# A mixture-of-experts stage with swapped matmul operands, eight buffers and a quarter of its weights loaded earlier

## What was changed

The expert stage goes from four buffers to eight and is written out for all 64 experts, without loops. The up products swap operands: the transposed rows are stationary and the weights of gate and up, 176 columns together, move. The result has tokens on the partitions, so silu(gate) x up is transposed by PE and copied by ScalarE (`hT`) before the down product, which moves back by one expert. The weights of every fourth expert (16 of 64, 4.2 MB) are no longer loaded in the stage; routing's SyncE loads them once the index store is issued, into memory that it shares with routing's early tiles.

```diff
-NX = 4
+NX = 8
+EVERY = 4
+NPRE = E0 // EVERY
+GW, DW = KC * 2 * I0, D
+
+class Ahead:
+    def __init__(self, space, more):
+        self.gu = space[:, 0:NPRE * GW].rearrange("p (n c g i) -> p n c g i", n=NPRE, c=KC, g=2)
+        self.dn = more[0:I0, 0:NPRE * DW].rearrange("p (n d) -> p n d", n=NPRE)
+        self.space, self.more = space, more
+
+    def load(self, sp, w, landed):
+        for n in range(NPRE):
+            sp.dma_start(self.gu[:, n], w["gu"][EVERY * n]).then_inc(landed, 16)
+            sp.dma_start(self.dn[:, n], w["dn"][EVERY * n]).then_inc(landed, 16)
+        sp.wait_ge(landed, 32 * NPRE)

 def routing(...):
-        xT = sb("xT", [P, KC, T])
+        front, back = Arena(ahead.space), Arena(ahead.more)
+        xT = back.take([P, KC, T], F32)
...
-        score = sb("score", [P, NT, E0])
-        sc = sb("sc", [P, NT, E0])
+        score = front.take([P, NT, E0], F32)
+        sc = front.take([P, NT, E0], F32)
...
             sp.dma_start(idx_out.rearrange("(t p) k -> p t k", p=P), idx[:]).then_inc(stored, 16)
+            sp.wait_ge(up_done, 4)
+            ahead.load(sp, w, ahead_in)

 def expert_steps(eng, step):
-    for e in range(NX):
+    for e in range(E0):
         step(expert(e))
-    with eng.Fori(1, E0 // NX - 1) as some:
-        for par in range(NX):
-            step(Tile(some, par, NX, E0))
-    for e in range(E0 - NX, E0):
-        step(expert(e))

 def experts(...):
         def _(sp):
             def load(e):
+                if e.par % EVERY == 0:
+                    return
...
         def _(pe):
             def up(e):
-                pe.wait_ge(gu_in[e.par], e.half * 16 + 16)
+                held = e.par % EVERY == 0
+                if not held:
+                    pe.wait_ge(gu_in[e.par], e.half * 16 + 16)
                 pe.wait_ge(xT_done, e.times(1, 1))
                 if e.after(2):
                     pe.wait_ge(h_done, e.times(1, -1))
-                for g in range(2):
-                    for c in range(KC):
-                        mm = pe.matmul(pg[e.par % 2][0:I0, g, :], gu[e.par][:, c, g, :], xT[e.par % 2][:, c, :],
-                                       start=(c == 0), stop=(c == KC - 1))
+                for c in range(KC):
+                    both = ahead.gu[:, e.t // EVERY, c] if held else gu[e.par][:, c]
+                    mm = pe.matmul(pg[e.par % 2][:].rearrange("p g i -> p (g i)"), xT[e.par % 2][:, c, :],
+                                   both.rearrange("p g i -> p (g i)"), start=(c == 0), stop=(c == KC - 1))
                 mm.then_inc(up_done, 1)
+            def turn_inner(e):
+                pe.wait_ge(h_done, e.times(1, 1))
+                if e.after(2):
+                    pe.wait_ge(hT_done, e.times(1, -1))
+                pe.transpose(ph[e.par % 2][:], h[e.par % 2][:], ident[:]).then_inc(h_turned, 1)
+
             def step(e):
                 if e.before(1):
                     turn(e.plus(1))
                 up(e)
+                if e.after(2):
+                    down(e.plus(-2))
                 if e.after(1):
-                    down(e.plus(-1))
+                    turn_inner(e.plus(-1))
...
         def _(act):
+            def turned_inner(e):
+                act.wait_ge(h_turned, e.times(1, 1))
+                if e.after(2):
+                    act.wait_ge(down_done, e.times(1, -1))
+                act.copy(hT[e.par % 2][:], ph[e.par % 2][:]).then_inc(hT_done, 1)
+
             def step(e):
                 if e.before(1):
                     rows(e.plus(1))
                 silu(e)
-                if e.after(2):
-                    store(e.plus(-2))
+                if e.after(1):
+                    turned_inner(e.plus(-1))
+                if e.after(3):
+                    store(e.plus(-3))
```

More of the change, by code:

```diff
@@ L863, in routing @@
 def routing(nc, gs, x1_all, xn2, c0, c1, ck, w, shared_out, idx_out, y_zero, slot_ids, slot, mine, wt, keysT, keysN,
-            aw, bp):
+            aw, bp, ahead):
     ctx = ExitStack()
@@ L896, in routing @@
         group = sb("group", [P, NT, G0])
-        gt = sb("gt", [P, NT, G0, G0])
-        eq = sb("eq", [P, NT, G0, G0])
+        gt = front.take([P, NT, G0 * G0], F32).rearrange("p t (a b) -> p t a b", a=G0)
+        eq = front.take([P, NT, G0 * G0], F32).rearrange("p t (a b) -> p t a b", a=G0)
         rank = sb("rank", [P, NT, G0])
         best = sb("best", [P, NT, K0])
-        gone = sb("gone", [P, NT, E0])
+        gone = front.take([P, NT, E0], F32)
         sel = sb("sel", [P, NT, E0])
@@ L932, in routing @@
         zeroed = gs("r_zeroed")
+        ahead_in = gs("r_ahead_in")
         block = ctx.enter_context(nc.Block())
@@ L1162, in expert_steps, with experts @@
 def expert_steps(eng, step):
-    for e in range(NX):
+    for e in range(E0):
         step(expert(e))
-    with eng.Fori(1, E0 // NX - 1) as some:
-        for par in range(NX):
-            step(Tile(some, par, NX, E0))
-    for e in range(E0 - NX, E0):
-        step(expert(e))
-def experts(nc, gs, xn2, w, c0, slot_ids, slot, mine, wt, wk, y_out, early):
+def experts(nc, gs, xn2, w, c0, slot_ids, slot, mine, wt, wk, y_out, early, ahead):
     ctx = ExitStack()
@@ L1183, in experts @@
         ident = c0["ident"]
-        gu = [sb(f"gu{i}", [P, KC, 2, I0]) for i in range(NX)]
-        dn = [sb(f"dn{i}", [I0, D]) for i in range(NX)]
+        gu = [None if i % EVERY == 0 else sb(f"gu{i}", [P, KC, 2, I0]) for i in range(NX)]
+        dn = [None if i % EVERY == 0 else sb(f"dn{i}", [I0, D]) for i in range(NX)]
         ids = [sb(f"ids{i}", [P, 1], U32) for i in range(NX)]
@@ L1188, in experts @@
         xT = [sb(f"xT{i}", [P, KC, P]) for i in range(2)]
-        sg = [sb(f"sg{i}", [I0, P]) for i in range(2)]
-        h = [sb(f"h{i}", [I0, P]) for i in range(2)]
+        sg = [sb(f"sg{i}", [P, I0]) for i in range(2)]
+        h = [sb(f"h{i}", [P, I0]) for i in range(2)]
+        hT = [sb(f"hT{i}", [I0, P]) for i in range(2)]
         y = [sb(f"y{i}", [P, D]) for i in range(NX)]
@@ L1193, in experts @@
         pt = [ps(f"pt{i}", [P, KC, P]) for i in range(2)]
-        pg = [ps(f"pg{i}", [P, 2, P]) for i in range(2)]
+        pg = [ps(f"pg{i}", [P, 2, I0]) for i in range(2)]
+        ph = [ps(f"ph{i}", [I0, P]) for i in range(2)]
         py = [ps(f"py{i}", [P, D]) for i in range(2)]
@@ L1205, in experts @@
         silu_done = gs("e_silu")
-        h_done = gs("e_h")
+        h_done, h_turned, hT_done = gs("e_h"), gs("e_h_turned"), gs("e_hT")
         down_done = gs("e_down")
@@ L1267, in up, with down @@
                     pe.wait_ge(h_done, e.times(1, -1))
-                for g in range(2):
-                    for c in range(KC):
-                        mm = pe.matmul(pg[e.par % 2][0:I0, g, :], gu[e.par][:, c, g, :], xT[e.par % 2][:, c, :],
-                                       start=(c == 0), stop=(c == KC - 1))
+                for c in range(KC):
+                    both = ahead.gu[:, e.t // EVERY, c] if held else gu[e.par][:, c]
+                    mm = pe.matmul(pg[e.par % 2][:].rearrange("p g i -> p (g i)"), xT[e.par % 2][:, c, :],
+                                   both.rearrange("p g i -> p (g i)"), start=(c == 0), stop=(c == KC - 1))
                 mm.then_inc(up_done, 1)
-            def down(e):
-                pe.wait_ge(dn_in[e.par], e.half * 16 + 16)
+            def turn_inner(e):
                 pe.wait_ge(h_done, e.times(1, 1))
                 if e.after(2):
+                    pe.wait_ge(hT_done, e.times(1, -1))
+                pe.transpose(ph[e.par % 2][:], h[e.par % 2][:], ident[:]).then_inc(h_turned, 1)
+            def down(e):
+                held = e.par % EVERY == 0
+                if not held:
+                    pe.wait_ge(dn_in[e.par], e.half * 16 + 16)
+                pe.wait_ge(hT_done, e.times(1, 1))
+                if e.after(2):
                     pe.wait_ge(y_done, e.times(1, -1))
-                pe.matmul(py[e.par % 2][:], h[e.par % 2][:], dn[e.par][:], start=True, stop=True).then_inc(down_done, 1)
+                pe.matmul(py[e.par % 2][:], hT[e.par % 2][:], ahead.dn[:, e.t // EVERY] if held else dn[e.par][:],
+                          start=True, stop=True).then_inc(down_done, 1)
             def step(e):
@@ L1284, in step @@
                 up(e)
+                if e.after(2):
+                    down(e.plus(-2))
                 if e.after(1):
-                    down(e.plus(-1))
+                    turn_inner(e.plus(-1))
             turn(expert(0))
             expert_steps(pe, step)
+            down(expert(E0 - 2))
+            turn_inner(expert(E0 - 1))
             down(expert(E0 - 1))
@@ L1303, in silu @@
                     act.wait_ge(h_done, e.times(1, -1))
-                act.activation(sg[e.par % 2][:], pg[e.par % 2][0:I0, 0, :], ACT.Silu).then_inc(silu_done, 1)
+                act.activation(sg[e.par % 2][:], pg[e.par % 2][:, 0, :], ACT.Silu).then_inc(silu_done, 1)
+            def turned_inner(e):
```

(30 more changed lines are left out.)

## The program it belongs to

```python
def _moe_experts(x, topk_idx, topk_w, w_gate, w_up, w_down):
    flat_e = topk_idx.reshape(-1)
    rows = jnp.repeat(jnp.arange(n), K)
    ...
    buf = jnp.zeros((E, CAP, H), x.dtype).at[flat_e, p].add(x[rows] * valid[:, None])
    g = jnp.einsum('ech,ehi->eci', buf, w_gate)
    u = jnp.einsum('ech,ehi->eci', buf, w_up)
    y = jnp.einsum('eci,eih->ech', jax.nn.silu(g) * u, w_down)
    y_tok = y[flat_e, p] * (topk_w.reshape(-1) * valid)[:, None]
    return jnp.zeros((n, H), x.dtype).at[rows].add(y_tok)
...
x = x + jnp.tanh(g_ffn[0]) * _L0_ffn_ref(_layernorm(x, axis=-1), ...)
```

## Where the time went without the edit

| What | Value |
|---|---|
| median of three runs | 1206.06 us (1204.51 to 1209.91) |
| profiled execution, its own time | 1204.67 us |
| its span | 1202.8 us |
| mean granted PE clock | 0.906 |
| index store of routing issued | 467.4 us |
| last one-hot matmul of the slot table | 493.4 us |
| first and last up matmul of the expert stage | 502.4 and 622.4 us |
| first index load of the second attention | 628.9 us |

### One profiled run, no edit

The page is one execution under the profiler, slowest core; times in us unless marked ns, Lnnn a source line. Parts: engine busy times, 40 slices in busy tenths (PEclk is TensorE's granted clock), DMA queues, the critical chain, the costliest instruction groups (busy, mean ns, idle before and its releaser), DMA issues. The chain is left out here.

```text
span 1202.8 us, 22508 instructions
## 1 busy us (share of the span) xinstructions
PE 986.5 (82%) x6744; PEld 620.2 (52%) x6744; DVE 701.7 (58%) x1581; ACT 457.6 (38%) x864; POOL 452.7 (38%) x591
## 2 busy tenths in 40 slices
PE   1588888888886778488862779999999598999998
PEld 1244444444435335377752557776677373375567
DVE  5477788878844865555555567777776434212210
ACT  1056666666664222133320335554554322201100
POOL 0645454545300101367738577777762100000000
PEclk9589999999997865699995889999999867999999
DMA  4601101010002022399983533444430000000001
GB/s 134 228 20 29 34 21 36 18 36 23 16 20 79 19 87 56 92 289 277 281 238 101 195 87 91 87 90 81 87 69 12 0 1 1 1 17 1 18 1 35
DMA packets 80395, 90.41 MB, mean 75 GB/s; under 512 B 20284, under 2 KB 73301, under 8 KB 79861
## 3 DMA queue, kind: packets, MB, share of 16 engines
q1 hardware_dynamic: 57493, 51.95, 13.8%
q0 software_dynamic: 9216, 25.18, 9.5%
q10 hardware_dynamic: 13632, 12.59, 3.1%
HBM read 67.85 MB, written 19.47 MB: 73 GB/s over the span
## 5 line engine op out<-in xcount | busy, mean ns | idle before, releaser
L714 DVE TENSOR_REDUCE a_top<-a_mx 128x2 f32<-128x512 f32 x256 | 170.3, 684 | 45.2 <-PE a_mx L480 43.5
L634 ACT ACTIVATE a_prob<-a_sc 128x512 f32<-128x512 f32 x256 | 151.5, 602 | 100.7 <-PE a_sc L489 100.1
L1881 POOL DMA_INDIRECT b_rows<-d_y,b_ix x128 | 134.8, 1053 | 52.6 <-issue 36.9
L489 PE MATMUL a_sc<-a_qkT 50*128 50x256 bf16 x512 | 95.6, 279 | 15.4 <-DVE a_top L714 13.1
L480 PE MATMUL a_mx<-a_qkT 48*128 48x256 bf16 x512 | 98.8, 286 | 10.8 <-DVE a_qkT L706 8.3
L2110 PE MATMUL f_ph<-f_xT,constants 128*128 128x512 f32 x208 | 105.4, 640 | 0.8 <-ACT f_hT L2165 0.8
L2127 PE MATMUL f_po<-constants,f_hT 128*128 128x256 f32 x416 | 90.9, 379 | 0.0
L2165 ACT ACTIVATE f_hT<-f_ph 128x512 f32<-128x512 f32 x52 | 30.9, 597 | 150.1 <-PE f_ph L2110 150.1
L2127 PEld LDWEIGHTS f_po<-constants,f_hT 128*128 128x128 f32 x416 | 78.4, 189 | 12.0 <-issue 0.7
L542 PE MATMUL a_pv<-a_prob,a_va 128*32 128x256 f32 x1024 | 80.0, 397 | 2.3 <-ACT a_prob L634 0.8
L1710 PE MATMUL b_pb<-b_qc,constants 96*128 96x128 f32 x512 | 71.4, 298 | 9.8 <-DVE b_qr L1982 6.0
(11 more groups left out here) (264 smaller groups left out, 1919.7 us busy)
## 6 DMA issues: line engine op xcount, KB each, us to landing
e_gu<-in_gu SPq DMA_DIRECT2D x64, 176.0 KB
d_y<-e_y ACTq DMA_DIRECT2D x64, 128.0 KB
e_dn<-in_dn SPq DMA_DIRECT2D x64, 88.0 KB
constants<-in_w SPq DMA_DIRECT2D x2, 1664.0 KB
ln_x<-in_x SPq DMA_DIRECT2D x4, 512.0 KB
a_xn<-x_all SPq DMA_DIRECT2D x16, 128.0 KB
a_cx<-in_ctx SPq DMA_DIRECT2D x16, 128.0 KB
constants<-in_wo SPq DMA_DIRECT2D x1, 2048.0 KB
```

Source lines behind the costliest of these rows:

```text
L489: mm = pe.matmul(sc[h % 2][:, c, :], t[rows, 1, h // 2, c, :], t[rows, 0, h // 2, :, :], start=True, stop=True)
L634: act.activation(prob[h % NPROB][:], sc[h % 2][:], ACT.Exp, scale=float(HD0) ** -0.5).then_inc(exp_done, 1)
L714: dve.tensor_reduce(top[tl.par][:, h // 2, h % 2, :], mx[h % 2][:], AX.X, ALU.max).then_inc(max_done, 1)
L1881: pool.indirect_dma_start(rows[tl.par][:, k, :], None, y_in, bass.IndirectOffsetOnAxis(ap=ix[tl.par][:, k:k + 1], axis=0), bounds_check=NO ...
```

## On the chip

Change in run time: -2.8%.

The kernel after takes 1173.89 us (1170.82 to 1176.09, four runs) where the kernel before took 1207.62 (1204.51 to 1209.91, four runs): ratio 0.9721, 95% interval 0.9683 to 0.9758, so 33.7 us less. The profiled executions differ by 28.6 us (spans 1202.8 and 1174.2 us), and nearly all of it lies in the expert stage: from the first gather to the second attention's first index load it took 132.7 us (496.2 to 628.9) and takes 107.6 (494.5 to 602.1). Up products of the kernel before, then of the kernel after (weights loaded in the stage, and the held ones): count, durations, first and last start.

The account below looks back on a forecast made before the run. The prediction took transfers to bound the first expert stage, with PE and GpSimd close behind. Its sum was 1206 - 15 (fewer weight loads) + 1 (longer drain), about 1191 us, range 1183 to 1201.

Parts of the forecast that it names:

- That transfers bound the stage: First expert stage: transfers set its 1.875 us per expert, at DMA share 0.91 and 275 GB/s, with PE and GpSimd close behind.
- Eight buffers "cover a late gather": Expert stage: eight buffers absorb a gather that lands late; stated as a condition, with no time in the sum.
- PE's saving of 0.12 us per expert: Up products: 1.05 us becomes 0.72 plus 0.21 for one more transpose; PE without its idle needs about 1.5 us.
- A quarter of the loads ahead, 15 us: Expert stage: a quarter fewer weight loads cuts an expert from 1.875 to 1.64 us, 15 us less over 64.
- That the loads hide in the slot table's tail: Routing, behind the index store: the 4.2 MB load while DMA engines idle from about 467 to 495 us, costing nothing.
- The drain of about 1 us: End of the expert stage: one pipeline step more gives back about 1 us.
- The other side: Expert stage: gathers stay the pace or unrolled code is fetched late; 1.875 us stays, 1207 us; same 0.10, slower 0.06.

## Looking back

### Why the prediction was right in direction and wrong in size

The forecast was 1191 us, with a range of 1183 to 1201: 15 us less by fewer transfers, 1 us back by a longer drain. The main cause of the outcome is another, the depth of the buffers. With eight buffers in place of four and nothing else changed, the kernel took 1180.93 us, ratio 0.9807, 23 us less; the whole change gave 33.7 us (1207.62 to 1173.89 us, ratio 0.9721). In the traces the stage, from its first gather to the second attention's first index load, went from 132.7 us to 111.6 with the buffers alone and to 107.6 with the whole change. The rest takes the other two parts, swapped operands and loads ahead, together: about 10 us by the ratios, 7 by the times, 4.0 in the traces.

**That transfers bound the stage: wrong.** The forecast took a DMA share of 0.91 at 275 GB/s for a ceiling and made the stage shrink with its bytes, 15 us for a quarter of the weights. Eight buffers moved the same bytes at 346 GB/s and a share of 1.03. With the quarter moved ahead and four buffers, the share fell to 0.84 instead of staying at 0.91, and the stage got 5.3 us shorter, 2.3 of which came with writing it out alone. The trace of before had the sign: no engine was full, and PE's idle time, 14.3 us of it, ended with gathered rows. That was latency: a gather landed 4.7 us after its issue, and GpSimd could not issue further ahead, because an index copy waited for older rows to land and the gather for PE to free a buffer (14.8 us). With eight buffers, the old operands and the quarter ahead a gather still took 4.8 us to land, and PE was full. The Trainium skill, "DMA: Bandwidth & Descriptors", section Specifications, gives about 358 GB/s as the HBM limit of one core; the 275 GB/s of the kernel before lie well below it, which agrees with a stage that was not bounded by transfers before. The kernels with eight buffers moved 303 to 363 GB/s in their steady parts, once above that figure, so no run here shows it as a limit. The Trainium skill, "Perfetto Trace Analysis", section Engine Utilization, says that in a well-tuned kernel at least one engine should come near full use; here PE went from 34.08 to 39.98 busy us of 40.

**Eight buffers "cover a late gather": right, but left out of the sum.** The forecast named the depth as a condition and priced it at nothing. It was the largest term, 23 us. Not the gathers alone needed it: with eight buffers only for rows and indices the kernel took 1193.03 us, 11 us less, and PE then waited for weights (3.0 us before its up products from 515 to 575 us). How much of the other 12 us the weights and how much the outputs gave was not measured apart.

**PE's saving of 0.12 us per expert: mis-sized, and wrongly taken for slack.** Once the buffers are deep, PE is the pace: 20.00 of 20 us busy with eight buffers alone, at 1.53 us per expert (row transposes at 549.99 and 551.52 us). In the kernel after, with swapped operands, it is 1.36 us, 0.17 less. The forecast's 0.131 us per matmul came from busy time, which counts the end of the last matmul of each group; by starts, four products of 176 columns take 0.59 us, not 0.72, and the inner transpose 0.11, not 0.21. Swapped operands and deep buffers without the loads ahead took 1178.49 us, 2.4 us better than deep buffers alone and within the noise; the stage was as long, 111.6 us. PE then waited for weights again, at 1.51 us per expert and 347 to 363 GB/s, which fits transfers taking over from PE.

**A quarter of the loads ahead, 15 us: too much.** With the old operands and eight buffers it gave nothing (1180.87 against 1180.93 us). With swapped operands and eight buffers it gave 4.6 us by the times (1178.49 to 1173.89), 8.5 by the ratios (0.9792 and 0.9721) and 4.0 of the stage's length. With four buffers and the stage written out the kernel took 1193.38 us, 10 us less, and 2.5 of these came from writing it out (1201.58 us); that this time is near the forecast's 1191 looks like luck, for in the traces the loads moved made the stage only 3.0 us shorter. Why it helped there at all is not settled: the weights did not land sooner (4.4 us, and 4.1 in the kernel that was only written out), and for the gathers that kernel's records give no landing time.

**That the loads hide in the slot table's tail: fits.** The first up product stands at 502.7 us against 502.6 (the 502.4 of the forecast is the weight load before it). The idle time was shorter than the forecast read it: the DMA row of the kernel before is busy up to 474 us, not 467. It was enough: in the kernel after the loads were issued from 470.0 to 484.7 us, and SyncE waited 5.2 us more for the last, to about 490, before the last one-hot matmul at 491.7. **The drain of about 1 us: mis-sized.** It was 1.9 us, and 1.8 us more pass between the first gather and the first up product. At the drain PE had idled 2.0 us for the last gathered rows, and then four up products took 1.38 us instead of 0.76 at a mean granted clock of 0.63 from 590 to 600 us. **The other side**, that the gathers stay the pace or unrolled code comes late, did not come: in the kernel after PE was busy 39.98 of 40 us, and written out but otherwise as before the kernel was 0.2% faster (1201.58 us) and not slower. The forecast's terms add up to 1192, not 1191, which changes nothing.

### What to carry to other kernels

A stage in which no engine is full may be paced by a chain of waits, and its highest share need be no ceiling. Before dividing bytes by the bandwidth that happens to be reached, add up one round of the chain and divide it by the transfers in flight. Here a gather's landing (4.7 us), the next index copy (0.19) and the gap before the next gather (0.16) make about 5.05 us, and an index copy waits for the gather three experts back: an estimate of 1.68 us per expert, which is above PE's 1.53 already. The 1.875 us that the stage took hold further waits, for PE to free a buffer among them, which were not added up. When the chain is cut, the next limits stand close together, here PE at 1.53 us per expert with the old operands, transfers at 1.51 with all the weights and GpSimd at 1.38. So swapped operands alone gave 2.4 us beside deep buffers and loads ahead alone nothing, while the two together gave 7 (1180.93 to 1173.89 us). Read an engine's pace from the distance of starts in a stretch without gaps, not from busy time over a count.

### What the runs showed of the hardware

The DMA share of the profile can pass 1: it read 1.02 to 1.05 over stretches of 20 and 40 us, so it is no fraction of a capacity, and 0.91 did not mean nine tenths full. For the same traffic the bandwidth went from 275 to 346 GB/s with more transfers in flight. The landing time of a gather stayed (4.7 us with four buffers at 275 GB/s, 4.8 with eight at 303, the old operands and a quarter of the weights ahead). A float32 matmul record of 176 moving columns took 0.148 us by starts (0.59 / 4) while 128 columns took 0.109 (0.87 / 8, from 550.21 to 551.08 us with eight buffers alone), so the time went with the moving columns, and swapping the operands saved PE time (0.59 us in place of 0.87) although it added a transpose of 0.11 us.
